# Zero constant in the warming products, later bias products, first weights kept in two parts, and new order tables in an attention and MLP kernel

**Profiler page.** The page is one execution under the profiler, slowest core; times in us unless marked ns, Lnnn a source line. Parts: engine busy times, 40 slices in busy tenths (PEclk is TensorE's granted clock), DMA queues, the critical chain, the costliest instruction groups (busy, mean ns, idle before and its releaser), DMA issues.

```text
span 121.7 us, 3106 instructions; the slowest of 8 cores (120.1 to 121.7 us)
## 1 busy us (share of the span) xinstructions
PE 109.2 (90%) x1168; PEld 70.1 (58%) x1168; DVE 91.8 (75%) x223; ACT 68.5 (56%) x147; POOL 48.6 (40%) x57
## 2 busy tenths in 40 slices
PE   5999799687856999999999999999999999887990
PEld 4766564442224654647556657756665686676880
DVE  1792987989999979999598869997863544457752
ACT  1203217705225799957596766826769998515350
POOL 2440463301999589997830000297000193020000
PEclk9999999999999999999999999999999999999999
DMA  3889124559986515054231000000000000000101
GB/s 87 189 236 306 56 97 142 156 95 213 145 267 197 172 43 174 7 172 132 90 116 61 1 0 5 3 3 5 0 1 6 0 8 0 0 5 0 43 0 43
DMA packets 8976, 9.98 MB, mean 82 GB/s; under 512 B 1057, under 2 KB 7521, under 8 KB 8961
## 3 DMA queue, kind: packets, MB, share of 16 engines
q1 hardware_dynamic: 7754, 8.97, 26.1%
q10 hardware_dynamic: 1208, 0.82, 2.5%
HBM read 3.61 MB, written 0.26 MB: 32 GB/s over the span
## 4 chain that ended last, share of the span: by engine, by line
PE 72%; ACT 11%; DVE 8%; issue 3%; POOL 3%; DVEq 0%; ACTq 0%; POOLq 0%
PE bank L984 14%; PE bank L964 13%; PE bank L914 6%; PE bank L1060 6%; PE bank L772 5%; DVE partial L1385 4%; PE bank L927 3%; PE bank L789 3%; PE bank L961 3%; PE bank L924 3%; ACT rope L1128 2%; PE bank L992 2%; PE bank L903 2%; PE bank L1090 1%; PE bank L942 1%
## 5 line engine op out<-in xcount | busy, mean ns | idle before, releaser
L1385 DVE TENSOR_REDUCE partial<-bank 128x1 f32<-128x512 f32 (+2 forms) x72 | 44.8, 683 | 4.8 <-PE bank L914 3.8
L1211 ACT ACTIVATE probs<-bank 128x512 f32<-128x512 f32 (+2 forms) x80 | 40.0, 560 | 13.1 <-PE bank L964 12.6
L964 PE MATMUL bank<-qs_all,ks_all 97*128 97x256 f16 (+3 forms) x192 | 26.5, 246 | 0.0
L984 PE MATMUL bank<-probs,vg 128*9 128x256 f32 (+3 forms) x384 | 19.0, 327 | 0.0
L914 PE MATMUL bank<-ks_all,qs_all 96*128 96x256 f16 (+1 forms) x64 | 17.3, 327 | 1.6 <-ACT rope L1151 0.9
L964 PEld LDWEIGHTS bank<-qs_all,ks_all 97*128 97x128 f16 x192 | 15.0, 97 | 6.4 <-issue 1.7
L984 PEld LDWEIGHTS bank<-probs,vg 128*9 128x9 f32 x384 | 8.1, 90 | 8.5 <-issue 3.0
L716 POOL TENSOR_TENSOR rope<-rope 128x512 f32<-128x512 f32 x9 | 11.4, 1269 | 3.0 <-DVE rope L1319 2.1
L732 POOL TENSOR_SCALAR probs<-probs 128x256 f32<-128x256 f32 x4 | 3.4, 846 | 15.2 <-ACT probs L1211 15.2
L666 POOL TENSOR_TENSOR rstd<-rstd,power 128x2 f32<-128x2 f32 x6 | 4.2, 705 | 12.5 <-DVE rstd L1264 12.2
L914 PEld LDWEIGHTS bank<-ks_all,qs_all 96*128 96x128 f16 x64 | 5.8, 97 | 6.0 <-DVE partial L1385 1.9
(11 more groups left out here) (130 smaller groups left out, 175.7 us busy)
## 6 DMA issues: line engine op xcount, KB each, us to landing
ks_all<-klat_hi SPq DMA_DIRECT2D x14, 128.0 KB, 2.3
in_parts<-qk_parts SPq DMA_DIRECT2D x6, 192.0 KB, 4.0
cos_sin<-in_cos_sin SPq DMA_DIRECT2D x2, 512.0 KB, 6.4
ks_all<-klat_lo SPq DMA_DIRECT2D x8, 128.0 KB, 2.3
qs_all<-qlat_hi SPq DMA_DIRECT2D x6, 128.0 KB, 2.3
pack_bits<-in_bits SPq DMA_DIRECT2D x1, 448.0 KB, 5.5
x_keys<-in_x_keys SPq DMA_DIRECT2D x3, 128.0 KB, 3.8
qs_all<-qlat_lo SPq DMA_DIRECT2D x3, 128.0 KB, 3.8
```

What stands on the lines that cost most here:

```text
L964: last = nc.tensor.matmul(to[:, h, :], ks[g][0:SHIFT_ROW + 1, e * heads + h, j * P:(j + 1) * P], qs[g][0:SHIFT_ROW + 1, e * heads + h, q0: ...
L984: last = nc.tensor.matmul(bank[Y_BANK][h * L:h * L + HD + 1, q0 - half * HALF:q0 - half * HALF + n], vg[:, j, g * HG + h, :], probs[UNIT_N ...
L1211: nc.scalar.activation(probs[unit % RING][:, e * heads:(e + 1) * heads, 0:n], bank[S_BANKS[m % len(S_BANKS)]][:, 0:heads * n].rearrange("p ...
L1385: nc.vector.tensor_reduce(partial[:, g, h0:h0 + heads, half, slot:slot + 1].rearrange("p h o -> p (h o)"), job[:, 0:heads * w].rearrange(" ...
```

**Timings so far.**

- median of 3 runs: 123.91 us (123.87 to 124.03)
- profiled execution, its own time: 123.76 us
- its span on the slowest core: 121.7 us (cores 120.1 to 121.7)
- granted TensorE clock: 1.000 on every core but one at 0.998
- PE busy: 109.2 us, 90%
- DVE busy: 91.8 us, 75%
- ACT busy: 68.5 us, 56%
- POOL busy: 48.6 us, 40%

**Task.**

```python
x = x + attn(layernorm(x))            # x: (4, 1024, 128), 16 heads of 8, latent size 32
x = x + ffn(layernorm(x))

def attn(x):
    q, k, v = heads(split(x @ c_attn_w.T + c_attn_b))
    q_lat, k_lat, v_lat = q @ q2l_w.T + q2l_b, k @ kv2l_w.T + kv2l_b, v @ kv2l_w.T + kv2l_b
    q_lat = q_lat * cos + rotate_half(q_lat) * sin
    k_lat = k_lat * cos + rotate_half(k_lat) * sin
    att = softmax(causal((q_lat @ wqk_w.T + wqk_b) @ k_lat^T * 32 ** -0.5))
    return unheads((att @ v_lat) @ l2o_w.T + l2o_b) @ cproj_w.T + cproj_b

def ffn(x):                           # weights are +1 or -1 by boolean tables, widths 256-512-512-128
    h = relu(s0 * concat([x, -x]) @ w0) * 2
    h = relu(s1 * h @ w1) * 2
    return s2 * h @ w2
```

**Modification.**

- The warming products at the start read the constant zero (a tile of its own, cleared by VectorE, is gone). 14 products of 256 f32 columns become 14 units of 128 f32 columns, up to 4 in a product. The 4 warming products behind the first transposes are gone, and a later group has 4 units where it had 6 products of 512 bf16 columns.
- The fold of the first weights has k first, in its own bank, and ScalarE keeps k's part and q's part in two copies, q's behind the copies of the first transposes.
- The bias products stand behind the first four transposes.
- `partial` is filled with -1e30 by VectorE in 23 pieces; GpSimd did it in one.
- ScalarE normalises tiles 6 and 7. The sum of chunk 0 of k is made on GpSimd and rounded by ScalarE (`HI_FIRST` is empty); VectorE made its high part directly.
- One of the three transfers of chunk 1 of group 0's k goes out from GpSimd. Transfers of q's high part all go out from SP.
- The ring of `probs` has 7 buffers instead of 8, and nearly all order tables have new numbers.

```diff
-RING = 8
+RING = 7
-PRO = (('A', 'k', 0, 0), ('A', 'k', 0, 1), ('A', 'q', 0, 0), ('A', 'q', 0, 1), ('A', 'k', 1, 0), ('K', 0, 0),
-       ('A', 'k', 1, 1), ('W', 0, 0), ...
+PRO = (('A', 'k', 0, 0), ('A', 'k', 0, 1), ('A', 'q', 0, 0), ('A', 'q', 0, 1), ('K', 0, 0), ('A', 'k', 1, 1),
+       ('A', 'k', 1, 0), ('W', 0, 0), ...
-Q_LAG = 1
-J_AT = (-8.199, -6.425)
-WARM_AT = ((-11.56, 0), (-5.658, 0), (-4.716, 0), (-3.042, 6))
-U_AT = (-3.395, -0.44)
-GATHER_AT = -3.212
+Q_LAG = 0
+J_AT = (-8.203, -7.779)
+WARM_AT = ((-11.781, 0), (-5.971, 0), (-4.717, 0), (-3.146, 4))
+U_AT = (-1.957, -0.49)
+GATHER_AT = -3.897
...
-COS_ON_DVE = ((1, 2), (2, 0), (2, 1), (2, 2), (3, 2))
-ADD_ON_DVE = ((0, 1),)
+COS_ON_DVE = ((1, 2), (2, 0), (2, 1), (2, 2))
+ADD_ON_DVE = ()
-WARM_UP = (14, 0, 4)
-WARM_COLS = 1024
-CLEARED = 10
+WARM_UP = (14, 0, 0)
+CLEARED = 23
-NORM_ON_ACT = ()
-HI_FIRST = (0,)
-Q_HI_ON_SP = (1,)
+NORM_ON_ACT = (6, 7)
+HI_FIRST = ()
+Q_HI_ON_SP = (0, 1)
-LOADS_AT = -3.677
+LOADS_AT = -5.499
+K_COPY_ON_POOL = ((0, 1),)
+BIASES_LATE = True
-SHIFT_ON_ACT = ((2, 0),)
+SHIFT_ON_ACT = ((1, 0),)
-D_AT = (-7.278, -6.274)
+D_AT = (-4.069, -1.229)
...
-            def warm_up(matmuls, to=WARM_BANK, cols=BANK):
-                if cols > BANK:
-                    for _ in range(-(-matmuls * BANK // cols)):
-                        nc.tensor.matmul(bank[to][:, 0:BANK // 2], warm[:, 0:2 * P].bitcast(F32), warm[:, :].bitcast(F32), start=True, stop=True)
-                    return
+            zeros = nc.const_aps.tensor(0.0, [P, BANK], F32)
+            def warm_up(units, to=WARM_BANK):
+                while units:
+                    n = min(4, units & -units) if units < 4 else 4
+                    nc.tensor.matmul(bank[to][:, 0:n * P], zeros[:, 0:P], zeros[:, 0:n * P], start=True, stop=True)
+                    units -= n
...
+            for operand, w in ((1, wk_first), (0, wq_first)):
+                nc.tensor.matmul(bank[FOLD_BANKS[1 - operand]][:, 0:2 * P], w[:, 0:C],
+                                 lat_bd[:, operand * 2 * P:(operand + 1) * 2 * P], start=True, stop=True).then_inc(first_ready, 1)
...
                 if n == 0:
+                    if BIASES_LATE:
+                        first_biases()
                     warm_up(WARM_UP[2])
-                    pe.wait_ge(first_w_kept, DIRECT)
...
+                elif step[0] == "K" and step[1:] in K_COPY_ON_POOL:
+                    g, chunk = step[1:]
+                    pool.wait_ge(*hi_kept(g, chunk))
+                    stack_k(nc.gpsimd, g, chunk, 2, k_hi, k_copied[(g, chunk)])
```

More of the change, by code:

```diff
@@ L57 @@
 DIRECT = 1
-PRO = (('A', 'k', 0, 0), ('A', 'k', 0, 1), ('A', 'q', 0, 0), ('A', 'q', 0, 1), ('A', 'k', 1, 0), ('K', 0, 0),
-       ('A', 'k', 1, 1), ('W', 0, 0), ('A', 'q', 1, 0), ('Q', 0, 0), ('A', 'q', 1, 1), ('K', 0, 1), ('W', 0, 1),
+PRO = (('A', 'k', 0, 0), ('A', 'k', 0, 1), ('A', 'q', 0, 0), ('A', 'q', 0, 1), ('K', 0, 0), ('A', 'k', 1, 1),
+       ('A', 'k', 1, 0), ('W', 0, 0), ('A', 'q', 1, 0), ('Q', 0, 0), ('A', 'q', 1, 1), ('K', 0, 1), ('W', 0, 1),
        ('Q', 0, 1))
@@ L108 @@
 MLP_STEPS = ("turn_y", "project", "turn_xn", "layer0", "layer1", "layer1_end", "layer2")
-MAX_AT = {(0, 0): (-5.166, -2.331), (0, 1): (-2.519, -0.501), (1, 1): (0.995, 1.535), (2, 1): (1.772, 2.498),
-          (3, 1): (2.74, 3.539), (1, 0): (3.495, 4.201), (2, 0): (3.909, 4.489), (3, 0): (3.848, 4.729)}
-LATENTS_AT = {1: (-1.847, -0.296), 2: (-0.563, 1.482), 3: (0.648, 2.332)}
+MAX_AT = {(0, 0): (-5.653, -2.197), (0, 1): (-2.501, -0.501), (1, 1): (0.995, 1.535), (2, 1): (1.794, 2.467),
+          (3, 1): (2.74, 3.539), (1, 0): (3.461, 4.182), (2, 0): (3.799, 4.489), (3, 0): (3.848, 4.729)}
+LATENTS_AT = {1: (-1.879, -0.364), 2: (-0.351, 1.44), 3: (0.649, 2.333)}
 M_LAG = 0.222
-W_FRAC = 0.598
-Q_LAG = 1
-J_AT = (-8.199, -6.425)
-LAT_AT = -4.108
-WARM_AT = ((-11.56, 0), (-5.658, 0), (-4.716, 0), (-3.042, 6))
-U_AT = (-3.395, -0.44)
-GATHER_AT = -3.212
[L124 to L130, removed]
+W_FRAC = 0.591
+Q_LAG = 0
+J_AT = (-8.203, -7.779)
+LAT_AT = -4.197
+WARM_AT = ((-11.781, 0), (-5.971, 0), (-4.717, 0), (-3.146, 4))
+U_AT = (-1.957, -0.49)
+GATHER_AT = -3.897
+V_AT = 2.445
+E_AT = 0.691
+FOLD_AT = (0.161, 2.596)
+P_AT = 5.646
+MLP_AT = (6.371, 6.777, 8.062, 8.496, 10.612, 11.146, 14.086)
+TAIL_AT = (8.578, 10.127, 11.279, 14.585, 14.969, 17.799, 19.84)
 DVE_PARTS = ((1, 0), (1, 2), (2, 0), (2, 1), (2, 2), (3, 2))
-COS_ON_DVE = ((1, 2), (2, 0), (2, 1), (2, 2), (3, 2))
-ADD_ON_DVE = ((0, 1),)
+COS_ON_DVE = ((1, 2), (2, 0), (2, 1), (2, 2))
+ADD_ON_DVE = ()
 KLO_ON_DVE = ((0, 1),)
@@ L147 @@
 TABLES_AFTER = 0
-LOADS_AT = -3.677
-NUDGE = {('E', 7): -0.232, ('S', 4, 6, 0): -0.527, ('B', 0, 1, 2): 1.015, ('V', 4, 2): 0.247,
[5 rows of a table removed]
+LOADS_AT = -5.499
+NUDGE = {('E', 7): -0.232, ('S', 4, 6, 0): -0.527, ('V', 0, 3): -0.13, ('V', 4, 3): -0.165, ('R', 0, 1): -0.617,
[4 rows of a table added]
 GATHER_ON_ACT = ()
-SHIFT_ON_ACT = ((2, 0),)
+LOADS_ON_POOL = False
+K_COPY_ON_POOL = ((0, 1),)
+BIASES_LATE = True
+SHIFT_ON_ACT = ((1, 0),)
 Z_ON_POOL = False
@@ L359, in build @@
         power = sb("power", [P, TPC])
-        warm = sb("warm", [P, BANK], BF16)
         stats = sb("stats", [P, NT, 6])
@@ L426, in build @@
         fold_in, out_in, own_in, mlp_in = (sem(n) for n in ("fold_in", "out_in", "own_in", "mlp_in"))
-        warm_set, pool_set = sem("warm_set"), sem("pool_set")
-        first_in, first_ready, first_w_kept, first_b_kept = (sem(n) for n in ("first_in", "first_ready", "first_w_kept", "first_b_kept"))
+        partial_set, pool_set = sem("partial_set"), sem("pool_set")
+        first_in, first_ready, first_w_kept, biases_ready, first_b_kept = (
+            sem(n) for n in ("first_in", "first_ready", "first_w_kept", "biases_ready", "first_b_kept"))
         lat_hi_kept, lat_split = sem("lat_hi_kept"), sem("lat_split")
@@ L447, in build @@
         q_stacked = [[sem(f"q_stacked{g}{n}") for n in range(2 if g == 0 else 1)] for g in range(NG)]
+        k_copied = {c: sem(f"k_copied{c[0]}{c[1]}") for c in K_COPY_ON_POOL}
         k_stacked = [[sem(f"k_stacked{g}{chunk}") for chunk in range(CHUNKS)] for g in range(NG)]
@@ L496, in build, with wait_k_stacked @@
         GATHER, STACK = 2 * DMA, 3 * DMA
+        def wait_k_stacked(eng, g, chunk):
+            if (g, chunk) in K_COPY_ON_POOL:
+                eng.wait_ge(k_stacked[g][chunk], STACK - DMA)
+                eng.wait_ge(k_copied[(g, chunk)], DMA)
+            else:
+                eng.wait_ge(k_stacked[g][chunk], STACK)
         def wait_stacks(eng, g, chunks):
@@ L502, in wait_stacks @@
             for chunk in range(chunks):
-                eng.wait_ge(k_stacked[g][chunk], STACK)
+                wait_k_stacked(eng, g, chunk)
         def first_made(operand, n, kind):
@@ L557, in stack_rows, with stack_k @@
             return slice(n, PARTS, ROW_STEP) if ROW_STEP > 1 else slice(n * L, (n + 1) * L)
-        def stack_k(eng, g, chunk, row, part):
+        def stack_k(eng, g, chunk, row, part, done=None):
             cols = slice(chunk * BANK, (chunk + 1) * BANK)
-            eng.dma_start(ks[g][stack_rows(row), :, cols], part[g % 2][:, cols]).then_inc(k_stacked[g][chunk], DMA)
+            eng.dma_start(ks[g][stack_rows(row), :, cols], part[g % 2][:, cols]).then_inc(done or k_stacked[g][chunk], DMA)
         def stack_q(eng, g, n, row, part):
@@ L628, in _ @@
                         stack_k(sp, g, chunk, 0, k_hi)
-                        stack_k(sp, g, chunk, 2, k_hi)
+                        if step[1:] not in K_COPY_ON_POOL:
+                            stack_k(sp, g, chunk, 2, k_hi)
                     sp.wait_ge(klo_kept[g][chunk], 1)
@@ L645, in _ @@
                     gather(sp, [g for g in range(DIRECT, NG) if g not in GATHER_ON_ACT])
-                elif step[0] == "N":
+                elif step[0] == "N" and not LOADS_ON_POOL:
                     late_loads()
@@ L669, in _ @@
             nc.gpsimd.memset(power[:, :], -0.5).then_inc(pool_set, 1)
-            nc.gpsimd.memset(partial[:, :, :, :, :], NEG).then_inc(pool_set, 1)
             nc.gpsimd.memset(vg[:, :, :, HD:HD + 1], 1.0).then_inc(pool_set, 1)
@@ L745, in _ @@
                                             ALU.subtract).then_inc(klo_kept[g][chunk], 1)
+                elif step[0] == "N" and LOADS_ON_POOL:
+                    pool.wait_ge(gathered[DIRECT], GATHER)
+                    nc.gpsimd.dma_start(packs["fold"][:, :], d["fold"]).then_inc(fold_in, DMA)
+                    nc.gpsimd.dma_start(packs["out"][:, :], d["out_w"]).then_inc(out_in, DMA)
+                    nc.gpsimd.dma_start(packs["bits"][:, :], d["bits"]).then_inc(mlp_in, DMA)
+                    nc.gpsimd.dma_start(x_own[:, :, :].rearrange("p t c -> p (t c)"), d["x_own"]).then_inc(own_in, DMA)
                 elif step == ("Z",) and Z_ON_POOL:
@@ L767, in _ @@
         def _(pe):
-            def warm_up(matmuls, to=WARM_BANK, cols=BANK):
```

(49 more changed lines are left out.)

**Forecast.** Waits were taken to run through TensorE to about 24 us, mostly VectorE's row maxima to 40 us, then TensorE's attention products. A gain of 2.5 us less 0.3 us took 123.9 to 121.7 us, range 120.3 to 123.7 us.

**After the run.** About level: a run takes 0.49% less time than it did.

The changed kernel takes 123.29 us (median of 8 runs, 122.85 to 123.54) against 123.84 us for the kernel before (8 runs, 123.67 to 124.03). The ratio is 0.9951, 95% interval 0.9931 to 0.9970: half a per cent faster. The direction and the range of the prediction hold; the gain is 0.55 us where 2.2 us was forecast.

The account below looks back on a forecast made before the run.

Parts of the forecast that it names:

- Half the warming columns: Start, TensorE: 14 units of 128 columns replace 14 products of 256, 3.2 us at the same pace, ending near 4 us.
- the forecast's chain: Start, TensorE: warming products until 7.77 us, then folded weights, bias products and four more warming products, all waited for.
- The first rope product moves from 12.05 to about 9.5 us: Opening, VectorE: first rope product starts at about 9.5 us instead of 12.05 us, 2.5 us won.
- VectorE's own work comes last: Before the first rope product: latents near 7.5 to 8.5 us, cosine table near 9.2, VectorE's normalising ends near 9.3.
- The later stages pass it on nearly whole: After the opening: VectorE and TensorE are busy, so the 2.5 us earlier start is passed on almost whole.
- Less 0.3 us for the new order: Later stages: new order may move some tenths either way; 0.3 us is subtracted from the 2.5 us gain.
- The way to a slower kernel: Opening: half the warming, then a pause, leaves TensorE slow; with a worse order 125.5 us; slower given 0.11.

**Why the prediction was right in direction and wrong in size.**

The prediction said: the opening gets 2.5 us shorter, the later stages pass that on, less 0.3 us for the new order, so 2.2 us in all, with a low chance that TensorE stays at its slow pace. Measured: 0.55 us (123.84 to 123.29 us, ratio 0.9951). The step that failed is the clock: the sum had no term for a loss of it on some of the cores, and that loss took back most of the gain.

**Main cause.** The change took from TensorE the dense unread products that stood between the first transposes and the first latents, and on some cores of every execution the granted clock falls to 0.50 (1.2 GHz) for 3.4 us, from 9 to 10.4 us on, just as the first latents start. The latents of k (the first of the attention's operands to be made) then take 3.0 to 3.6 us instead of 1.9. Of two cores that reach them at the same time, the one that falls has a span 1.7 us longer, 120.7 against 119.0 us. Cores that keep the clock have a median span of 118.7 us, cores that fall 121.0 us; 28 of 64 fell, at least one in each execution, and the slowest core sets the time. An estimate from these runs: the longest full-clock core of each execution had 119.0 to 119.7 us, and the time lies some 2.1 us above the longest span, so without a fall the kernel would take about 121.5 us. The kernel before with its four warming products behind the transposes taken out, and nothing else, shows the same fall (14 of 32 cores) and went from 123.78 to 124.95 us.

In the changed kernel it is not enough to put such products back at the same place: with 0.86 us of them ahead of the first latents 34 of 80 cores fell (in the profiled execution one in the opening and one near 26 us). There the place decides too. Eight units (1.72 us at full clock) ahead of the transposes, with a later group of four units made eight, left no core fallen among 80. The same products with the opening's eight directly ahead of the first latents, on another chip, left 29 of 80 fallen (in the profiled execution one in the opening and one near 32 us). How the earlier start and the moved bias products share in this was not separated.

**"Half the warming columns": wrong, a miscount.** The trace lists 14 matrix instructions of 256 columns for the group. They are seven f32 products, each run as two instructions; seven times 256 is 1,792 columns, and so is fourteen times 128. The description of the change that stands ahead of the prediction has the same mistake. The group lasts 6.31 us after the change and 6.32 us before on the cores shown; it only starts 0.68 us earlier (0.77 instead of 1.45 us). The opening is shorter by that and by the 0.86 us of products behind the transposes, together 1.5 us; the second was in the forecast's chain but not a term of its own.

**"The first rope product moves from 12.05 to about 9.5 us": 2.5 us forecast, 1.6 us measured.** The rope product is the first work of VectorE on the latents. On the four full-clock cores it starts at 9.84 to 10.64 us, median 10.2; on the eight cores of before at 10.90 to 12.05 us, median 11.8. The forecast took the latest of those, 12.05 us, for all. It was right that VectorE's own work comes last: on three of the four the product follows VectorE's last normalising and the sum of the first biases, which waits 0.34 us more and was not in the forecast. On the fallen cores it starts at 11.15 to 11.17 us and waits for the latents.

**"The later stages pass it on nearly whole": the traces fit. "Less 0.3 us for the new order": the wrong sign.** Full-clock cores end 2.4 us earlier than those of before (118.7 against 121.1 us, medians of different sessions). With the opening timed as before and the rest as changed, full-clock cores had 120.4 us: 0.7 us won by tables and transfers, 1.7 us by the opening. So the forecast's 2.2 us nearly holds for a core at full clock, and that is luck: 0.8 us too much for the opening and 1.0 us too little for the order cancel.

**The way to a slower kernel: the right engine, the wrong mechanism.** The prediction saw TensorE stay at the pace of its warming products on all cores, at 125.5 us. In fact the fold of the first weights, right behind the warming, took the same 1.06 us on the cores that fell and on the fastest, and the clock was lost 2.7 to 3.3 us after the end of the warming group, on some cores only. The loss was priced as a whole defeat and not as a part of the faster outcome: fallen cores end at 121.0 us, 0.1 us ahead of the cores of before, where those at full clock are 2.4 us ahead.

The Trainium skill, page "TensorE: Matmul & The Clock Gate", Part 1, calls the throttled state the default, says that activity releases it, and that the moment of release varies, by where the first product lands in a window that runs on by itself. The traces agree that the moment varies: the warming instructions start 0.85 us apart on every core, and the step to 0.43 us comes after 3.5 us on core 7 of the changed kernel and not before 6 us on core 2.

A second weak place was made by the new order at 24 to 26 us. With the opening timed as before it cost three of eight profiled cores 1.5 to 2 us; eight units of warming products there instead of four, in time that was idle, brought 124.48 down to 123.57 us (on another chip) and left no core fallen among 72. Whether the changed kernel itself loses anything there was not tried alone; none of its profiled cores fell at that place. Not tried either: filling the opening's stretch without lengthening the chain.

**What to carry to other kernels.**

Before taking out work that nobody reads, ask what it holds up: after such a change read the granted clock of each core, not that of one. Here filler held the clock ahead of the sparse stretch and not behind it, and it was free only where the engine was idle. A gain that seven cores make is nothing if the eighth does not. Compare a moment of one core with the same moment of all cores before it goes into a sum. Count products by the program, not by the instructions of the trace.

**What the runs showed of the hardware.**

The fall can come with TensorE listed as busy in every microsecond before it. On core 2 of the changed kernel it had run, from 7 us on, four fold instructions on 32 rows, four transposes and eight one-column bias instructions, at 100% busy. A busy share on the page does not show that the clock is safe.

The granted clock on record is 1.00 from the start, though the warming products run at half pace. The weight loads between them, on core 7 (start us, busy us, instruction, wait), lie 0.85 us apart at first and 0.43 us later:

```profile
1.75 0.34 PEld L794 LDWEIGHTS bank<-const-float32-0.0 128*128 128x128 f32 x1 [0.52 <-issue]
2.61 0.34 PEld L794 LDWEIGHTS bank<-const-float32-0.0 128*128 128x128 f32 x1 [0.52 <-issue]
4.01 0.19 PEld L794 LDWEIGHTS bank<-const-float32-0.0 128*128 128x128 f32 x1 [0.24 <-issue]
4.44 0.19 PEld L794 LDWEIGHTS bank<-const-float32-0.0 128*128 128x128 f32 x1 [0.24 <-issue]
```

The length of the warming group tells which cores fall in the opening. Take the profiled executions of the changed kernel, of the kernel before without its four products, and of the changed kernel with the biases moved back, with four units behind the biases, and with eight there. In these five, all 9 cores with a group of 5.71 us or more fell in the opening, and none of the 31 with 5.67 us or less. Take the kernel before, the two kernels with the opening timed as before, and the one with eight units ahead of the transposes. In these four, 17 cores had a group of 5.70 us or more, and none fell there. Since the group is the same work on every core, a long one means that the core reached full pace late. That less dense work is then left ahead of the sparse stretch is a reading of this, not a measurement.
